# Weight pieces loaded into the space of their low parts, half of a normalization on VectorE, and other steps for the low parts

**Profiler page.** The page is one execution under the profiler, slowest core; times in us unless marked ns, Lnnn a source line. Parts: engine busy times, 40 slices in busy tenths (PEclk is TensorE's granted clock), DMA queues, the critical chain, the costliest instruction groups (busy, mean ns, idle before and its releaser), DMA issues.

```text
span 177.8 us, 3261 instructions
## 1 busy us (share of the span) xinstructions
PE 145.4 (82%) x980; PEld 129.4 (73%) x980; DVE 107.5 (60%) x317; ACT 86.3 (49%) x202; POOL 75.9 (43%) x113
## 2 busy tenths in 40 slices
PE   2979996997995999994699699999999999992000
PEld 2978775875784899882678599999999998891000
DVE  4855972676446676689972566566556653188800
ACT  3033653566569244397101535666556654288300
POOL 4276776004030000000067775777777756206460
PEclk9999999999998799999759999999999999997555
DMA  3984240440193853400013332324433310193130
GB/s 109 283 285 158 59 118 6 140 140 2 14 292 109 240 165 119 144 0 2 0 46 101 103 107 87 90 64 119 85 102 86 114 64 0 53 338 146 59 118 0
DMA packets 8018, 18.97 MB, mean 107 GB/s; under 512 B 1887, under 2 KB 2912, under 8 KB 8002
## 3 DMA queue, kind: packets, MB, share of 16 engines
q1 hardware_dynamic: 5026, 11.55, 20.4%
q0 software_dynamic: 2976, 7.22, 14.1%
HBM read 14.56 MB, written 5.11 MB: 111 GB/s over the span
## 4 chain that ended last, share of the span: by engine, by line
PE 54%; ACT 11%; DVE 7%; issue 4%; POOL 2%; DMA 2%; POOLq 1%; DVEq 0%; ACTq 0%
PE tp L1130 19%; PE yall L1130 17%; PE z L1130 9%; PE yall L1362 3%; PE z L1158 3%; DMA xr<-wx_dram 2%; ACT w_hi L614 2%; ACT xn L604 2%; ACT yall L773 2%; ACT work L697 2%; POOL out_dram L591 2%; DVE xr L949 1%; DVE xs L1120 1%; DVE xs L1118 1%; PE z L1296 1%
## 5 line engine op out<-in xcount | busy, mean ns | idle before, releaser
L581 POOL DMA_INDIRECT rows_out<-yp,row x23 | 23.0, 999 | 10.1 <-issue 5.2
L543 POOL DMA_INDIRECT xr<-rows_in,src x9 | 8.9, 992 | 40.8 <-DVE src L1037 38.4
L697 ACT ACTIVATE work<-z 128x512 f32<-128x512 f32 (+1 forms) x12 | 7.2, 601 | 30.1 <-PE tp L1130 29.9
L1089 DVE TENSOR_TENSOR hp<-sp_,tp 128x176 f32<-128x176 f32 x23 | 7.8, 338 | 16.6 <-ACT sp_ L734 16.4
L1046 DVE TENSOR_TENSOR work<-work,tp 128x512 f32<-128x512 f32 x10 | 6.9, 687 | 16.3 <-ACT work L697 9.2
L543 POOL DMA_INDIRECT stage<-rows_in,src x14 | 13.7, 976 | 4.3 <-issue 4.0
L1130 PE MATMUL tp<-w_hi,h_hi 128*128 x46 | 15.1, 328 | 0.0
L1130 PE MATMUL yall<-ws_hi,h_hi 128*128 128x256 f32 (+1 forms) x48 | 13.3, 306 | 2.0 <-ACT h_hi L677 2.0
L1130 PE MATMUL tp<-w_lo,h_hi 128*128 x46 | 14.8, 323 | 0.0
L1130 PE MATMUL yall<-w_hi,h_hi 128*128 x46 | 14.8, 322 | 0.0
L734 ACT ACTIVATE sp_<-tp 128x176 f32<-128x176 f32 x23 | 7.3, 318 | 14.0 <-PE tp L1130 14.0
(11 more groups left out here) (215 smaller groups left out, 435.6 us busy)
## 6 DMA issues: line engine op xcount, KB each, us to landing
stage<-wx_dram SPq DMA_DIRECT2D x7, 608.0 KB, 3.8
stage<-ws_dram SPq DMA_DIRECT2D x4, 384.0 KB, 4.1
stage<-rows_out SPq DMA_DIRECT2D x3, 512.0 KB, 5.8
stage<-ctx_t_dram SPq DMA_DIRECT2D x4, 256.0 KB, 4.1
rows_in<-xn SPq DMA_DIRECT2D x2, 512.0 KB
xr<-ws_dram SPq DMA_DIRECT2D x2, 384.0 KB, 5.8
xr<-wx_dram SPq DMA_DIRECT2D x1, 608.0 KB, 3.8
xr<-rows_out SPq DMA_DIRECT2D x1, 512.0 KB, 7.3
```

The costliest lines, as they stand in the source:

```text
L543: nc.gpsimd.indirect_dma_start(out=row_buf(j), out_offset=None, in_=rows_in, in_offset=bass.IndirectOffsetOnAxis(ap=src[:, j:j + 1].bitcas ...
L581: nc.gpsimd.indirect_dma_start(out=rows_out, out_offset=bass.IndirectOffsetOnAxis(ap=row[:, j:j + 1].bitcast(U32), axis=0), in_=yp[:, j % ...
L697: nc.scalar.activation(sg[rows(u), u % 2], s[0][0:n], ACT.Silu).then_inc(silu_ok, 1)
L1089: nc.vector.tensor_tensor(hp[:, j % 2, 0:F2], sp_[:, j % 2], slot[j % 2][1][:, F2:2 * F2], ALU.mult).then_inc(hp_ok, 1)
```

**Starting point.**

| | before |
|---|---|
| time, median of 3 (range) | 180.75 us (180.27 to 180.76) |
| time of the profiled execution | 179.56 us |
| its span | 177.8 us |
| busy PE / DVE / ACT / POOL | 145.4 / 107.5 / 86.3 / 75.9 us |
| token gathers, issue to landing (median of 8) | 3.6 us |
| loads of expert weight pieces, issue to landing (median) | 3.8 us |
| DMA rate, slices 2 and 3 of 40 (4.4 to 13.3 us) | 283, 285 GB/s |
| DMA rate, slices 6 and 7 (22.2 to 31.1 us) | 118, 6 GB/s |

**Reference program.**

```python
x = x + xattn(layernorm(x), token_ids, ctx, ctx, ctx)     # 4 experts by token id, silu(x Wg) * (x Wu), Wd
x = x + ffn(layernorm(x), ...)

# ffn:
probs = softmax(xf @ gate_w.T);  top_p, top_i = top_k(probs, 2)
h = silu(einsum('nc,efc->enf', xf, expert_fc1)) * einsum('nc,efc->enf', xf, expert_fc2)
y = einsum('ne,enc->nc', combine, einsum('enf,ecf->enc', h, expert_proj))
shared = silu(xf @ shared_fc1.T) * (xf @ shared_fc2.T) @ shared_proj.T
y = y + sigmoid(xf @ shared_gate_w.T) * shared
```

**Change tried.** The staging buffers of the weights go. Each raw piece is loaded to the place where its low part will stand (`w_raw` is given up at once, so that `w_lo` gets the same addresses; `ws_raw` likewise), and the subtraction works in place. So a load needs no buffer to come free; pieces from 3 on wait for the second token gather alone. The stores of the normalized rows are issued after all loads. VectorE normalizes tiles 4 to 7 in the second block's first step; ScalarE rounds the first hidden tile before it keeps those rows. Pieces 7 and 8 are rounded ahead of the first step, and the step after `p` has no piece any more.

```diff
-HI_STEPS = {UNITS[u]: 7 + u for u in range(7)}
-LO_STEPS = {UNITS[u]: 7 + u for u in range(7)}
-STORE_AFTER = 9, 11
+HI_FIRST = 7, 8
+HI_STEPS = {UNITS[u]: n for u, n in zip((1, 2, 3, 4, 6), range(9, NSTG))}
+LO_STEPS = {UNITS[u]: n for u, n in zip((0, 1, 2, 3, 4, 6, 7), range(7, NSTG))}
+
+LOAD_AFTER = {3: 1}
...
+        with nc.sbuf_tensor("w_raw", [P, E2 * WX], F32) as w_raw:
+            pass
         w_lo = sb("w_lo", [P, E2 * WX], F32R)
...
+        with nc.sbuf_tensor("ws_raw", [P, NJS, WT], F32) as ws_raw:
+            pass
         ws_lo = sb("ws_lo", [P, NJS, WT], F32R)
...
         def stage_views(n):
-            raw = stage_buf(n)
+
             if n < NJS:
-                return ws[n], raw, ws_hi[:, n], ws_lo[:, n]
+                return ws[n], ws_raw[:, n], ws_hi[:, n], ws_lo[:, n]
             e = n - NJS
-            return wx[e], raw, wx_hi[:, e], wx_lo[:, e]
+            return wx[e], w_raw[:, e * WX:(e + 1) * WX], wx_hi[:, e], wx_lo[:, e]
...
-            freed = {4: 1, 5: 2, 6: 4, 7: 6, 10: 8, 11: 9, 12: 10, 13: 11}
             for n in range(NSTG):
-                if n in freed:
-                    sp.wait_ge(lo_ok, freed[n])
-                if n == 3:
-                    sp.wait_ge(mask_ok, 1)
-                if n == 8:
-                    sp.wait_ge(pair_ok, NP)
+
+                if n in LOAD_AFTER:
+                    sp.wait_ge(x_in[LOAD_AFTER[n]], 16)
                 view, dst, _, _ = stage_views(n)
                 sp.dma_start(dst, view).then_inc(stage_in[n], 16)
-                for h in range(2):
-                    if n == STORE_AFTER[h]:
-                        sp.wait_ge(xn_ok, NT + (h + 1) * TH)
...
+            for h in range(2):
+                sp.wait_ge(xn_ok, NT + (h + 1) * TH)
...
                 if j == RX:
-                    pool.wait_ge(lo_ok, NSTG)
+                    pool.wait_ge(pair_ok, NP)
...
             def keep_rows(b):
 
+                if b >= TH // 2:
+                    act.wait_ge(xn_ok, NT + 2 * b + 2)
...
             nc.scalar.copy(g_hi, g_raw[:]).then_inc(ghi_ok, 1)
+            for n in HI_FIRST:
+                split_hi(n)
...
-                    if u == 0:
-                        for t in range(TH, NT):
-                            normalize(t)
-                        keep_rows(2)
-                        keep_rows(3)
                     pending.append(u)
                     u += 1
-                if len(pending) > 1:
+                if len(pending) > 1 or (pending and i == 0):
                     split_h(pending.pop(0))
+                if i == 0:
+                    keep_rows(2)
+                    keep_rows(3)
...
+            def normalize(t):
+                dve.wait_ge(ln_ok, t + 1)
+                nc.vector.tensor_scalar(xn[:, t], yflat[:, t * D:(t + 1) * D], rstd[:, t:t + 1], shift[:, t:t + 1],
+                                        ALU.mult, ALU.add).then_inc(xn_ok, 1)
...
-                if len(pending) > 1 or (pending and kind == "q"):
+                if i == 0:
+                    for t in range(TH, NT):
+                        normalize(t)
+                if len(pending) > 1 or (pending and (i == 0 or kind == "q")):
                     split_h(pending.pop(0))
```

More of the change, by code:

```diff
@@ L441, in _ @@
             sp.dma_start(g_raw[:], gate).then_inc(g_in, 16)
-            freed = {4: 1, 5: 2, 6: 4, 7: 6, 10: 8, 11: 9, 12: 10, 13: 11}
             for n in range(NSTG):
-                if n in freed:
-                    sp.wait_ge(lo_ok, freed[n])
-                if n == 3:
-                    sp.wait_ge(mask_ok, 1)
-                if n == 8:
-                    sp.wait_ge(pair_ok, NP)
+                if n in LOAD_AFTER:
+                    sp.wait_ge(x_in[LOAD_AFTER[n]], 16)
                 view, dst, _, _ = stage_views(n)
                 sp.dma_start(dst, view).then_inc(stage_in[n], 16)
-                for h in range(2):
-                    if n == STORE_AFTER[h]:
-                        sp.wait_ge(xn_ok, NT + (h + 1) * TH)
-                        t = h * TH
-                        sp.dma_start(rows_in[0:TOK].rearrange("(t p) d -> p t d", p=P)[:, t:t + TH],
-                                     xn[:, t:t + TH]).then_inc(sent, 16)
+            for h in range(2):
+                sp.wait_ge(xn_ok, NT + (h + 1) * TH)
+                t = h * TH
+                sp.dma_start(rows_in[0:TOK].rearrange("(t p) d -> p t d", p=P)[:, t:t + TH],
+                             xn[:, t:t + TH]).then_inc(sent, 16)
             sp.dma_start(rows_in[TOK:TOK + 1], xn[0:1, 0]).then_inc(sent, 16)
```

**Estimate beforehand.** Bound by chains through several engines in the first 57 us and between 74 and 87 us, TensorE saturated only between and in the expert loop; -1.0 + 2.0 - 2.5 - 1.7 = -3.2 us, or 177.5 us, range 174.0 to 181.0.

**After the run.** Faster: a run takes 1.5% less time than it did.

The kernel took 177.89 us after the change (177.73 to 177.99), against 180.60 us before: a ratio of 0.9851, with a 95% interval of 0.9834 to 0.9869, so 2.7 us faster. Some executions of a kernel are up to three per cent longer than its others; medians and ranges count them, ratios leave them out. The two profiled executions lie nearer to each other than the medians, 177.73 against 179.56 us; their spans are 176.0 and 177.8 us, and traces are compared by these.

The account below looks back on a forecast made before the run.

Parts of the forecast that it names:

- The wait for a load: First block: ScalarE's 1.09 us wait for the load of weight piece 6 goes with early loads; about -1.0 us.
- Gathers among the loads: Ahead of the first block: early loads delay the last token gather, all on the path; 1 to 3 us, likeliest +2.0 us.
- a late gather holds up the issue of the next: Slower case: saturated queue delays several gathers in a row, each holding GpSimd's next issue, some 6 us; 182.5 us; slower 0.15.
- The wait at the second block's beginning: Second block's start: VectorE's normalizations and the hidden tile first remove TensorE's 2.0 us wait; -2.5 us, not the full 3.6 us.
- The low clock behind that wait: Second block: part of the low clock goes too; twelve matmuls took 2.96 us there against 1.36 us later; within -2.5 us.
- VectorE as the next limit: Second block: the second product stands behind four normalizations and a subtraction on VectorE, so -2.5 us is counted, not 3.6 us.
- The piece behind the count: Before the routing product, TensorE waits 4.0 us for VectorE; a 1.43 us weight subtraction and its rounding move elsewhere; -1.7 us.
- The clock fell behind the idle stretch: Before the routing product: the idle left is long enough that the clock was expected to fall as before; no size given.
- the first two terms: First block's load wait, -1.0 us, and the token gathers' delay among the early loads, +2.0 us.

**Why the prediction came out near the time, and where its reasons failed.**

The forecast was 177.5 us, 3.2 us less than before, and the kernel took 177.89 us, 2.7 us less. The size held in part by luck: one gain was given to the wrong cause, and two terms were mis-sized.

The main cause of the gain is that two weight pieces left places where TensorE waited for them. What they won, some 2 us each, is more than what the early loads cost.

- The first is the piece that left the step behind the count of the routed rows. There VectorE had to subtract it (1.43 us), after waiting for ScalarE's rounding, before it could start the comparisons for which TensorE stood still. With that piece put back the kernel took 179.98 us, against 177.89 us, and could not be told from before (ratio 1.0027, 0.9985 to 1.0069).
- The second is piece 7, whose rounding of 1.25 us moved ahead of the second block. With it rounded in that block's first step again the kernel took 180.23 us.
- The loss is that of the token gathers, which now share the DMA engines with the loads. With the loads held back until the last gather was in, the kernel took 174.89 us.

The early loads without either gain took 182.33 us, and 177.89 us with the two gains taken off, 2.1 and 2.3 us by the medians, is 182.3 us: the two add up.

Now the steps of the forecast, one by one.

- **The wait for a load, forecast -1.0 us.** ScalarE stood idle for 1.09 us ahead of rounding piece 6 because the load came late, and this idle time did vanish. But from the first edge step to the second block TensorE took 18.58 us instead of 18.93 us, 0.35 us less. Behind ScalarE's wait in the trace before, two of TensorE's steps (its transposes of the hidden rows) start 2.22 us apart, against 1.95 us for the steps ahead of them: TensorE had other products to do meanwhile. The term should have been read from TensorE's wait, not from ScalarE's.
- **Gathers among the loads, forecast +2.0 us of 1 to 3 us.** The mechanism was right, the size +3.1 us: the edge steps began at 31.40 instead of 28.30 us. Between 14 and 31 us the DMA engines were 99% busy, at 393 GB/s; the forecast had taken 280 to 290 GB/s from an earlier stretch. The slowest gather took 6.6 us instead of 4.8 us. The forecast also feared that a late gather holds up the issue of the next; that did not happen, as the last one was issued at 20.71 us, against 21.05 us before, and only landed late. (The 182.5 us given for that case are not the sum of its terms, which is 181.5 us.) With pieces 4 to 13 held back until the last gather had landed, the edge steps began at 27.88 us and the kernel took 174.89 us. So this cost is contention, and 2 to 3 us of it reach the end.
- **How the gathers are served.** Eight loads of 608 KB were issued between 14.0 and 18.2 us, and the DMA engines stayed full until about 30 us. The gather issued at 20.71 us, behind all of them, had landed by 27.02 us. The Trainium skill's page "DMA: Bandwidth & Descriptors", section "Queues, rings and completion order", says that each DMA engine takes turns between the queues that have work, one packet at a time. The trace agrees: among the gathers issued between 16 and 34 us the median was 6.3 us to landing, against 2.9 us before, so the gathers were slowed, not held until the loads were through.
- **The wait at the second block's beginning, forecast -2.5 us.** The size was right: from its first product to the second hidden tile's down products the block took 12.02 us instead of 14.82 us, 2.8 us less. The reason was wrong, and that the size held is luck. The forecast listed the normalizations, the row copies and a rounding ahead of the hidden tile, and gave the gain to VectorE's normalizations and the hidden tile's new place. With the normalizations back on ScalarE in the old order the kernel took 178.06 us, practically the same. With VectorE's normalizations and the new place kept, but piece 7 rounded in the first step again, it took 180.23 us, and TensorE waited 2.0 us one unit later, for VectorE. With neither it took 180.21 us, with 2.0 us of waiting for the hidden tile. What removed the wait is the rounding of piece 7, 1.25 us, at a time when ScalarE was idle: before the change ScalarE sat idle for 3.03 us ahead of the block's first activation, and the rounding stood where both the hidden tile and VectorE's subtraction waited for it. It seems to need no early load: in the kernel before, piece 7 was requested at 35.25 us, and its 0.63 MB were through by 39 us, long before the second block at 47.23 us. A kernel with this move alone was not run.
- **The low clock behind that wait.** The same stretch took 14.8 us where the clock fell behind the wait, 13.9 us in the one trace that had the wait of 2.0 us at full clock, and 12.0 us without the wait. So I estimate that of the 2.8 us some 1.9 us are waiting and 0.9 us the clock. The forecast had both in its term, and had counted on part of the clock.
- **VectorE as the next limit.** This was right: with the change TensorE waits 0.8 us for the second unit's product there. But the wait is 0.8 us too with the four normalizations on ScalarE and the hidden tile ahead of the row copies, so it doesn't hang on which engine normalizes.
- **The piece behind the count, forecast -1.7 us.** This was right: the comparisons started 1.8 us earlier (82.55 to 80.78 us in the chains), and the product that they feed 1.7 us earlier. Another 0.4 us followed by the first turn of routed rows. The clock fell behind the idle stretch in both kernels, as forecast, but rose sooner: the second half of the second unit behind it took 1.42 us instead of 2.29 us. These 0.4 us are not shown to come from the change. In three other runs with the same wait of 2.8 us, the way from that product to the first turn took 12.55, 13.60 and 14.07 us, against 13.58 us with the change and 13.98 us before.

The terms measured in the traces add up to -0.35 + 3.1 - 2.8 - 1.7 = -1.75 us, and the two spans differ by 1.8 us. The medians differ by 2.7 us, as the profiled execution of before was 1.0 us under its median. So by the traces the forecast of -3.2 us was too large by 1.4 us, and the first two terms make up the difference.

**What to carry to other kernels.**

Taking a buffer wait away lets every load start at once, so look first at which small transfers on the critical path will then share the DMA engines, and let the bulk wait for them: here one wait gave back 3.0 us by the medians. Where an engine works through a list while another waits, ask of each item on the list whether it could be done in an earlier idle stretch, and test the items one by one; the large, visible move (four normalizations to another engine) was worth nothing that could be measured, and the rounding of one weight piece, 1.25 us, everything. Ask too whether such a move needs the rest of the change: piece 7 had been there in time before, so its gain may be had without the early loads and their cost, which no run here tried. A wait of an engine that isn't the last to be waited for is not a gain of its own length: read the term from the engine that sets the end.

**What was not expected of the hardware.**

The loads and gathers from HBM together ran at 393 GB/s on average over 17 us, in a program on one core. The Trainium skill's page "DMA: Bandwidth & Descriptors", section "Specifications", gives about 358 GB/s as the HBM limit of a core and 435 GB/s as the ceiling of the fabric; the measurement lies between them, and it decides.

The same wait of TensorE was followed by a lower clock in some traces and not in others. Behind a wait of 2.0 us the mean granted clock between 56 and 66 us was 0.83 in the kernel before, with the early loads alone, and with piece 7 late and VectorE normalizing; in the last two it was 0.50, the lower of its two levels, from 60 to 62 us. It was 1.00 with piece 7 late and ScalarE normalizing, though TensorE waited 2.0 us there as well. Around 20 us TensorE waited 1.7 us for a gather both in this last kernel and in the one with the hidden tile first and ScalarE normalizing: the clock from 22 to 24 us was 1.00 in the one and 0.50 in the other. The waits of 0.8 us after the change and 0.9 us with ScalarE's normalizations in the old order, both before 60 us, were followed by a clock of 1.00.
